# Layer 1's scan: y products of two heads interleaved by column tile of TensorE

## The chip, the core and the metric

The kernel runs on one core of one Trainium2 chip. The metric is the device time of one launch in microseconds (us). TensorE is PE in the rows (PEld its weight loads), VectorE is DVE, ScalarE is ACT, GpSimd is POOL.

## What is computed

The kernel runs four layers, each an attention-like part and a feed-forward part with a LayerNorm behind each, over 4 sequences of 1024 tokens and 128 features, all in fp32 here. The change lies in layer 1's first part, a state-space layer (Mamba-2 form) with 4 heads of 64 features and a state of 64:

```python
A_bar = jnp.exp(A[None, None, :] * dt)
Bu = Bh[:, :, :, None, :] * (dt[..., None, None] * xh[..., None])
_, states = jax.lax.associative_scan(_binary_op, (A_bar[..., None, None], Bu), axis=1)
y = jnp.einsum('bthpn,bthn->bthp', states, Ch).reshape(b, T, D_INNER)
y = y * jax.nn.silu(gate)
y = y @ w_out
return residual + y
```

## The kernel before, in words

Each of the eight parts is a function that gives every engine its own instruction stream; the engines meet only through semaphores, and a barrier ends each block. All DMA traffic of the scan's operands is over before the scan begins.

`layer1_attn` computes the recurrence by chunks of 128 tokens: 8 chunks, in each of them the 4 sequences one after another, so 32 items in all. The first and the last chunk are written out; chunks 1 to 6 are a loop on every engine. Two buffers alternate (`q = j % 2`). For one item, in the order of the data:

- POOL stages the item's inputs (`stage`, L1201 to L1204).
- PE `prepare`: running sums of the decay per head (L1241), the same as columns (L1242), the transposed inputs (L1244) and the Gram matrix B times C (L1245).
- DVE: the difference of sums (L1309), two small operations (L1310, L1312), then `finish` of the item two back (L1292, L1293, L1296), then `gm` and `hd` (L1315, L1317).
- ACT: three exponentials (L1276 `decay`, L1277, L1278 `into`). They wait for the small operations of DVE, and for L1296 of the item two back, whose buffer they overwrite.
- DVE: `hw` (L1321), which waits for ACT, and `mix` (L1323). POOL: `cs` (L1213).
- PE, the y products: for each head `hd` times `mix` (L1258, contraction over 128 partitions) and, onto the same sum, `state` times `cs` (L1259, contraction over 64 partitions). Head h writes feature block f = h // 2 at partitions 0 to 63 or 64 to 127 of the PSUM tile `res`. The output's first partition fixes the columns of the PE array that the product uses, its column tile. Then the product for the state's change, `delta` (L1260).
- PE `project` of the item before (L1232), which waits for that item's L1296; DVE adds the result to `x_tok` one item later (L1301).

PE runs ahead by one item: its order is `prepare(n+1)`, wait for `mix(n)` and `cs(n)`, y products of n, `delta(n)`, `project(n-1)`, `prepare(n+2)`.

In the rows a shape such as 128*64 names the part of the array that a PE instruction uses: 128 partitions of contraction by 64 columns. Each fp32 product appears as two weight loads and two matmul records ("x2").

Of the kernel before, what the change touches and what calls it, by code (L numbers as in the profile page):

```python
# [16 lines left out]
P = 128  # L17
# [957 lines left out]
def layer1_attn(nc, keep, a):  # L975

    DI, H, HD, DS, K = 256, 4, 64, 64, 4
    NC_ = S // P
    F2 = DI // P
# [4 lines left out]
    with ExitStack() as st:  # L984
# [11 lines left out]
        with ExitStack() as st2:  # L996
# [3 lines left out]
            with ExitStack() as st3:  # L1000
# [12 lines left out]
                with nc.Block() as block:  # L1013

                    @block.sync
                    def _(sp):
                        for dst, src in [(w_in[:], a["L1_attn_w_in"]), (scale[:], a["L1_attn_norm_scale_col"]),
                                         (w_out[:], a["L1_attn_w_out"].rearrange("(k p) d -> p k d", p=P)),
                                         (conv_w[:].rearrange("p f k -> p (f k)"), a["L1_attn_conv_w_cols"]),
                                         (conv_b[:], a["L1_attn_conv_b_cols"]),  # L1020
                                         (a_log[:], a["L1_attn_A_log"].rearrange("(o h) -> o h", o=1).broadcast_to([P, H])),
                                         (dt_bias[:], a["L1_attn_dt_bias"].rearrange("(o h) -> o h", o=1).broadcast_to([P, H]))]:
                            sp.dma_start(dst, src).then_inc(loaded, 16)
                        sp.wait_ge(loaded, 16 * 7)
# [131 lines left out]
        with ExitStack() as st2:  # L1156
# [6 lines left out]
            gm, mix = c2.sb("gm", [P, 2, P]), c2.sb("mix", [P, 2, H, P])  # L1163
            hd, hw = c2.sb("hd", [P, 2, DI]), c2.sb("hw", [P, 2, DI])
            cs = c2.sb("cs", [DS, 2, H, P])
            state = c2.sb("state", [DS, B, DI])
# [8 lines left out]
            yT = lambda q, f: res[:, q, f * P:(f + 1) * P]  # L1175
# [7 lines left out]
            def over_chunks(engine, part):  # L1183

                part(0, True, False)
                with engine.Fori(1, NC_ - 1) as ck:
                    part(ck, False, False)
                part(NC_ - 1, False, True)

            def back(ck, j, steps):  # L1190

                return (ck, j - steps) if j >= steps else (ck - 1, j - steps + B)

            with nc.Block() as block:
# [25 lines left out]
                @block.tensor  # L1220
                def _(pe):
                    pe.sem_inc(y_ready, B)
                    pe.sem_inc(mixed, 2)
                    pe.sem_inc(added, 2)
                    pe.sem_inc(gated, 2)
                    pe.wait_ge(zeroed, 1)

                    def project(ck, j):
                        pe.wait_ge(gated, ck * B + (j + 3))
                        pe.wait_ge(added, ck * B + (j + 1))  # L1230
                        for f in range(F2):
                            ins = nc.tensor.matmul(fin[:, j % 2, 0:D], ys[:, j % 2, f], w_out[:, f], start=(f == 0), stop=(f == F2 - 1))  # L1232
                        ins.then_inc(out_ready, 1)

                    def prepare(ck, j):

                        q = j % 2
                        pe.wait_ge(staged, (ck * B + j) * NS + NS)
                        pe.wait_ge(mixed, ck * B + (j + 1))
                        for h in range(H):  # L1240
                            nc.tensor.matmul(run[:, q, h], acol[:, j, h:h + 1].to_broadcast([P, P]), keep.upto[:], start=True, stop=True)  # L1241
                        nc.tensor.matmul(col(q), keep.upto[:], acol[:, j], start=True, stop=True)  # L1242
                        for f in range(F2):
                            nc.tensor.transpose(htok(q)[:, f * P:(f + 1) * P], hs[:, j, f], keep.ident[:])  # L1244
                        nc.tensor.matmul(gram(q), bs[:, j], cT[:, ds(ck * P + j * S, P)], start=True, stop=True).then_inc(sums, 1)  # L1245

                    def chunk(ck, first, last):
                        for j in range(B):
                            q = j % 2
                            if not (last and j == B - 1):  # L1250
                                prepare(ck if j < B - 1 else ck + 1, (j + 1) % B)
                            pe.wait_ge(mixed, ck * B + (j + 3))
                            pe.wait_ge(pool_mixed, ck * B + (j + 1))
                            pe.wait_ge(gated, ck * B + (j + 1))
                            for h in range(H):
                                f, o = divmod(h * HD, P)
                                out = yT(q, f)[o:o + HD]
                                nc.tensor.matmul(out, hd[:, q, h * HD:(h + 1) * HD], mix[:, q, h], start=True, stop=False)  # L1258
                                nc.tensor.matmul(out, state[:, j, h * HD:(h + 1) * HD], cs[:, q, h], start=False, stop=True)  # L1259
                            nc.tensor.matmul(delta(q), ts[:, j], hw[:, q], start=True, stop=True).then_inc(y_ready, 1)  # L1260
                            if not (first and j == 0):
                                project(*back(ck, j, 1))

                    prepare(0, 0)
                    over_chunks(pe, chunk)
                    project(NC_ - 1, B - 1)

# [1682 lines left out]
```

## Time and profile before

| what | value |
|---|---|
| time, median of 3 runs | 2999.46 us (2995.33 to 3003.55) |
| time of the profiled execution | 2995.95 us |
| its span (first to last instruction) | 2994.2 us |
| granted clock of TensorE, mean over the span | 0.909 of full speed |
| PE busy in the span | 2474.0 us (83%), 21337 matmul records |
| DVE busy | 1874.6 us (63%) |
| ACT busy | 1384.3 us (46%) |
| POOL busy | 480.0 us (16%) |
| the scan of layer 1 | first matmul of `prepare` at 1256.8 us, last add at 1465.4 us |

A granted clock of 1.00 is the 2.4 GHz level, 0.50 the 1.2 GHz level. Busy PE time is modelled: matmuls are pipelined, and a record that covers another one's tail counts as busy. "issue" as a releaser is time in which the engine waited for nothing that the profile shows.

### The profile page before, as it was taken

The numbers are of one execution on the slowest core, as the hardware profiler recorded it, in microseconds if no ns is written. First come the engines' busy times: TensorE is split into PE (matmuls) and PEld (weight loads), VectorE is DVE, ScalarE is ACT, GpSimd is POOL, SyncE is SP. The second block draws the span as 40 slices with busy tenths as digits, with TensorE's granted clock in tenths as the row PEclk, the third lists the DMA queues.
The fourth block names the chain that finished last, engine by engine and source line by source line (L and its number), as shares of the span: only waits on it lengthen the run. The fifth ranks groups of instructions, "written<-read, shape, count | busy, mean of one in ns | idle before, by whom it ended". The sixth has DMA issues, their size and how long they took to land. (4 is left out here: it accounts for less than half of the span.)

```text
span 2994.2 us, 64621 instructions
## 1 busy us (share of the span) xinstructions
PE 2474.0 (83%) x21337; PEld 1411.3 (47%) x21338; DVE 1874.6 (63%) x3715; ACT 1384.3 (46%) x2505; POOL 480.0 (16%) x749
## 2 busy tenths in 40 slices
PE   4599999999949995499677599999948982658996
PEld 2133333333336773266454455555525652425774
DVE  4799999999952334588625777777753336733223
ACT  2388888888813334511232377777722321102222
POOL 1222222222200000044200022222222030300000
PEclk8699999999979997699798999999969996758998
DMA  2211111111120000000050000000041110000000
GB/s 71 76 33 34 34 33 33 34 33 32 34 65 0 0 0 7 0 1 0 9 170 29 11 20 21 18 18 18 18 129 35 37 42 8 11 18 0 0 0 28
DMA packets 75128, 86.79 MB, mean 29 GB/s; under 512 B 8898, under 2 KB 49326, under 8 KB 74798
## 3 DMA queue, kind: packets, MB, share of 16 engines
q1 hardware_dynamic: 73006, 81.67, 9.3%
q0 software_dynamic: 2048, 4.20, 0.5%
q8 instruction: 38, 0.62, 0.1%
q14 instruction: 36, 0.29, 0.0%
HBM read 59.37 MB, written 18.09 MB: 26 GB/s over the span
## 5 line engine op out<-in xcount | busy, mean ns | idle before, releaser
L868 DVE TENSOR_REDUCE l0h_negmax<-l0h_s 128x1 f32<-128x1024 f32 x528 | 633.7, 1222 | 53.4 <-PE l0h_s L785 26.1
L855 ACT ACTIVATE l0h_pT<-l0h_s 128x512 f32<-128x512 f32 x1024 | 556.0, 594 | 167.3 <-PE l0h_s L793 167.2
L2132 DVE TENSOR_REDUCE l2a_negmax<-l2a_sc 128x1 f32<-128x1024 f32 x256 | 310.0, 1216 | 134.9 <-PE l2a_sc L2034 134.9
L2112 ACT ACTIVATE l2a_pT<-l2a_sc,l2a_negmax 128x1024 f32<-128x1024 f32 x256 | 285.7, 1116 | 111.8 <-DVE l2a_negmax L2132 111.8
L793 PE MATMUL l0h_s<-l0h_qs,l0h_ks 112*32 112x512 bf16 x4096 | 336.3, 389 | 0.0
L804 PE MATMUL l0h_mix<-l0h_pT,l0h_vs 128*32 128x256 f32 x4096 | 312.0, 381 | 0.0
L2034 PE MATMUL l2a_sc<-l2a_qT,l2a_kT 64*128 64x512 f32 x512 | 254.4, 615 | 1.8 <-issue 1.8
L2034 PE MATMUL l2a_sc<-l2a_qT,l2a_kX 64*128 64x512 f32 x512 | 252.6, 615 | 0.0
L785 PE MATMUL l0h_s<-l0h_ks,l0h_qs 32*128 32x512 bf16 x1056 | 208.8, 393 | 25.9 <-DMA l0h_qs<-l_query_parts 18.7
L431 DVE SCALAR_TENSOR_TENSOR x_tok<-l3fex_res,l3f_comb,x_tok 128x128 f32 x256 | 72.1, 345 | 182.6 <-PE l3fex_res L380 177.9
L747 POOL TENSOR_TENSOR l0h_qs<-l0h_diag,l0h_mcut 16x1024 bf16<-16x1024 bf16 x65 | 138.3, 2128 | 293.9 <-DVE l0h_mcut L878 288.4
L793 PEld LDWEIGHTS l0h_s<-l0h_qs,l0h_ks 112*32 112x32 bf16 x4096 | 99.2, 93 | 180.5 <-ACT l0h_pT L855 106.7
L431 DVE SCALAR_TENSOR_TENSOR x_tok<-l0fex_res,l0f_comb,x_tok 128x128 f32 x256 | 72.1, 344 | 157.9 <-PE l0fex_res L380 157.9
L380 PE MATMUL l3fex_res<-l3f_down,l3fex_hid 128*128 128x256 f32 (+1 forms) x768 | 170.1, 378 | 0.0
L785 PEld LDWEIGHTS l0h_s<-l0h_ks,l0h_qs 32*128 32x128 bf16 x1056 | 49.7, 91 | 246.3 <-issue 209.7
L380 PEld LDWEIGHTS l3fex_res<-l3f_down,l3fex_hid 128*128 128x128 f32 (+1 forms) x768 | 145.4, 189 | 31.9 <-issue 12.3
L1998 POOL TENSOR_TENSOR l2a_vs<-l2a_xv,l2a_share 128x128 f32<-128x128 f32 x256 | 102.1, 399 | 357.6 <-DVE l2a_share L2145 357.6
L2046 PEld LDWEIGHTS l2a_out<-l2a_pT,l2a_vs 128*32 128x32 f32 x4096 | 103.9, 109 | 97.3 <-issue 69.7
L409 ACT ACTIVATE l3fex_hid<-l3fex_raw,l3f_b_up 128x512 f32<-128x512 f32 (+1 forms) x96 | 65.8, 686 | 176.2 <-PE l3fex_raw L369 174.0
L409 ACT ACTIVATE l0fex_hid<-l0fex_raw 128x512 f32<-128x512 f32 x128 | 76.5, 598 | 148.6 <-PE l0fex_raw L369 148.6
L2046 PE MATMUL l2a_out<-l2a_pT,l2a_vs 128*32 128x128 f32 x4096 | 138.6, 276 | 1.0 <-POOL l2a_vs L1998 1.0
L380 PEld LDWEIGHTS l0fex_res<-l0f_w,l0fex_hid 128*128 128x128 f32 x1024 | 123.1, 192 | 27.0 <-issue 27.0
(636 smaller groups left out, 3942.7 us busy)
## 6 DMA issues: line engine op xcount, KB each, us to landing
l0h_qs<-l_query_parts SPq DMA_DIRECT2D x402, 32.0 KB
l2a_kX<-l2a_kT SPq DMA_DIRECT2D x64, 128.0 KB, 2.3
l0h_ks<-l_key_parts SPq DMA_DIRECT2D x268, 16.0 KB
l0h_ks<-l_key_parts SPq DMA_DIRECT2D x134, 32.0 KB
l1f_w<-in_L_ffn_e_W SPq DMA_DIRECT2D x1, 4096.0 KB
l1f_wg<-in_L_ffn_e_Wg SPq DMA_DIRECT2D x1, 4096.0 KB
l_query_parts<-l0p_parts SPq DMA_DIRECT2D x8, 384.0 KB, 2.5
l_key_parts<-l0p_parts SPq DMA_DIRECT2D x8, 384.0 KB, 2.4
```

The lines of the kernel that those rows point to most:

```text
L380: ins = nc.tensor.matmul(result(u % 2, j), hid[0:w.shape[0], u % 2, f, j * P:(j + 1) * P], w, start=(f == 0), stop=(f == nf - 1))
L409: nc.scalar.activation(hid[0:rows[f], u % 2, f], raw[0:rows[f], place], func, **kw).then_inc(hid_ready, 1)
L431: ins = nc.vector.scalar_tensor_tensor(out=keep.x_tok[:, ds(t * D, D)], in0=result(u % 2, j)[:, e * D:(e + 1) * D], scalar=comb[:, ds(t * ...
L785: ins = nc.tensor.matmul(s1[:, t % 2, o * GW:(o + 1) * GW], qs[group, r, t * P:(t + 1) * P], ks[group, r, o * GW:(o + 1) * GW], start=True ...
L793: ins = nc.tensor.matmul(s2[k * V1:(k + 1) * V1, o], ks[0:FULL, r, t * P + k * V1:t * P + (k + 1) * V1], qs[0:FULL, r, o * GW:(o + 1) * GW ...
L804: ins = nc.tensor.matmul(mix[k * V1:(k + 1) * V1, q, 0:QB], vs[:, q, t], pT[:, t % TR, k * QB:(k + 1) * QB], start=(t == 0), stop=(t == QT ...
L855: nc.scalar.activation(pT[:, t % TR, o * GW:(o + 1) * GW], s2[:, o], ACT.Exp, scale=INV).then_inc(exp_done, 1)
L868: nc.vector.tensor_reduce(negmax[:, q, 0, t:t + 1], s1[:, t % 2], AX.X, ALU.max, negate=True).then_inc(max_done, 1)
L2034: ins = nc.tensor.matmul(sc[:, slot, half * GW:(half + 1) * GW], keys, qT[rows, r], start=True, stop=True)
L2046: ins = nc.tensor.matmul(out[g * VP:(g + 1) * VP, half * P:(half + 1) * P], vs[:, i, j], pT[:, i, j * P:(j + 1) * P], start=(kt == 0 and h ...
L2112: nc.scalar.activation(pT[:, kt % RING], sc[:, slot], ACT.Exp, bias=negmax[:, slot:slot + 1], accum_out=total[:, kt % RING:kt % RING + 1]) ...
L2132: nc.vector.tensor_reduce(negmax[:, slot:slot + 1], sc[:, slot], AX.X, ALU.max, negate=True).then_inc(max_done, 1)
```

## The change

The eight y products of an item are the same eight products with the same operands, outputs and accumulation flags. They are issued in another order: for each feature block f first the `mix` products of its two heads, which lie on different column tiles, and then the `cs` products of these two heads. No wait, semaphore, buffer or other instruction changes.

```diff
-                            for h in range(H):
-                                f, o = divmod(h * HD, P)
-                                out = yT(q, f)[o:o + HD]
-                                nc.tensor.matmul(out, hd[:, q, h * HD:(h + 1) * HD], mix[:, q, h], start=True, stop=False)
-                                nc.tensor.matmul(out, state[:, j, h * HD:(h + 1) * HD], cs[:, q, h], start=False, stop=True)
+                            for f in range(F2):
+                                pair = [(f * (P // HD) + o, yT(q, f)[o * HD:(o + 1) * HD]) for o in range(P // HD)]
+                                for h, out in pair:
+                                    nc.tensor.matmul(out, hd[:, q, h * HD:(h + 1) * HD], mix[:, q, h], start=True, stop=False)
+                                for h, out in pair:
+                                    nc.tensor.matmul(out, state[:, j, h * HD:(h + 1) * HD], cs[:, q, h], start=False, stop=True)
```

On PE, in the first item of the scan, the stream of before reads as follows from the Gram matrix (L1245) over the y products to `delta` (L1260); the last two numbers are the output's partitions and columns:

```order
L1245 MATMUL l1s_mid<-l1a_cT,l1s_bs 128x128
L1258 MATMUL l1s_res<-l1s_mix,l1s_hd 64x128
L1259 MATMUL l1s_res<-l1s_cs,l1s_state 64x128
L1258 MATMUL l1s_res<-l1s_mix,l1s_hd 64x128
L1259 MATMUL l1s_res<-l1s_cs,l1s_state 64x128
L1258 MATMUL l1s_res<-l1s_mix,l1s_hd 64x128
L1259 MATMUL l1s_res<-l1s_cs,l1s_state 64x128
L1258 MATMUL l1s_res<-l1s_mix,l1s_hd 64x128
L1259 MATMUL l1s_res<-l1s_cs,l1s_state 64x128
L1260 MATMUL l1s_res<-l1s_hw,l1s_ts 64x256
```

The kind of product, and with it the shape on the array, changes between any two neighbours. The changed kernel has at the same place (its `cs` product is L1260, its `delta` L1261):

```order
L1245 MATMUL l1s_mid<-l1a_cT,l1s_bs 128x128
L1258 MATMUL l1s_res<-l1s_mix,l1s_hd 64x128 x2
L1260 MATMUL l1s_res<-l1s_cs,l1s_state 64x128 x2
L1258 MATMUL l1s_res<-l1s_mix,l1s_hd 64x128 x2
L1260 MATMUL l1s_res<-l1s_cs,l1s_state 64x128 x2
L1261 MATMUL l1s_res<-l1s_hw,l1s_ts 64x256
```

Four pairs of one kind stand in the place of eight alternating products. The other 31 items are changed in the same way, and nothing moves on another engine.

## Rows read from the trace of the kernel before

**Rows 1.** The page: the span of the profiled execution

```profile
span 2994.2 us, 64621 instructions
```

**Rows 2.** Busy time by engine, most of the scan: PE, PEld, DVE, ACT, POOL, clock, DMA

```profile
1290.00:1440.00 150.00, 143.76 (x885) 92.24 (x883) 126.20 (x343) 28.93 (x72) 69.31 (x125) 1.00 0.00 0
```

**Rows 3.** Waits, 1270 to 1455 us: us in total, times, longest

```profile
ACT l1s_decay L1276 <- DVE l1s_state L1296: 150.6, 30, 8.8
...
DVE l1s_hw L1321 <- ACT l1s_into L1278: 27.9, 30, 1.0
...
PE l1s_res L1258 <- DVE l1s_mix L1323: 6.2, 24, 0.3
...
DVE l1s_gap L1309 <- PE l1s_mid L1245: 4.2, 1, 4.2
```

**Rows 4.** Timeline of one item in the loop: start us, us, engine, line

```profile
1351.57 1.75 DVE L1323 TENSOR_TENSOR l1s_mix<-l1s_decay,l1s_gm 128x512 f32<-128x512 f32 x1
...
1353.38 0.43 PE L1258 MATMUL l1s_res<-l1s_mix,l1s_hd 128*64 128x128 f32 x2 [0.25 <-DVE l1s_mix L1323]
...
1353.74 0.19 PEld L1259 LDWEIGHTS l1s_res<-l1s_cs,l1s_state 64*64 64x64 f32 x2 [0.17 <-issue]
...
1355.45 0.41 DVE L1296 TENSOR_TENSOR l1s_state<-l1s_res,l1s_state 64x256 f32<-64x256 f32 x1
...
1356.03 0.63 ACT L1276 ACTIVATE l1s_decay<-l1s_gap 128x512 f32<-128x512 f32 x1 [4.92 <-DVE l1s_state L1296]
...
1356.84 0.71 PE L1232 MATMUL l1s_fin<-l1a_w_out,l1s_ys 128*128 128x128 f32 x4
...
1357.39 1.06 PE L1241 MATMUL l1s_run<-upto,l1s_acol 128*128 128x128 f32 x8
...
1357.70 1.75 DVE L1323 TENSOR_TENSOR l1s_mix<-l1s_decay,l1s_gm 128x512 f32<-128x512 f32 x1
...
1358.29 0.28 PE L1242 MATMUL l1s_mid<-l1s_acol,upto 128*128 128x4 f32 x2
```

**Rows 5.** PE timeline in layer 2: 16 products on four column tiles, and what follows

```profile
1901.64 1.08 PE L2046 MATMUL l2a_out<-l2a_pT,l2a_vs 128*32 128x128 f32 x32
1902.66 0.44 PE L2055 MATMUL l2a_side<-ident,l2a_outT 128*128 128x128 f32 x2
```

**Rows 6.** Timeline of the scan's first items

```profile
1260.29 2.07 PE L1241 MATMUL l1s_run<-upto,l1s_acol 128*128 128x128 f32 x8
...
1263.04 0.79 PE L1245 MATMUL l1s_mid<-l1a_cT,l1s_bs 64*128 64x128 f32 x2
1265.36 0.69 PE L1258 MATMUL l1s_res<-l1s_mix,l1s_hd 128*64 128x128 f32 x2 [1.53 <-DVE l1s_mix L1323]
...
1270.29 1.11 PE L1260 MATMUL l1s_res<-l1s_hw,l1s_ts 128*64 128x256 f32 x2
1271.34 1.99 PE L1241 MATMUL l1s_run<-upto,l1s_acol 128*128 128x128 f32 x8
...
1274.17 1.15 DVE L1309 TENSOR_SCALAR l1s_gap<-l1s_run,l1s_mid 128x128 f32<-128x128 f32 x4 [4.18 <-PE l1s_mid L1245]
```

**Rows 7.** Timeline of the scan's last item, y products

```profile
1456.80 0.43 PE L1258 MATMUL l1s_res<-l1s_mix,l1s_hd 128*64 128x128 f32 x2 [1.75 <-DVE l1s_mix L1323]
...
1461.26 1.11 PE L1260 MATMUL l1s_res<-l1s_hw,l1s_ts 128*64 128x256 f32 x2
```

**Rows 8.** Busy time by engine and clock, columns as in rows 2

```profile
1457.40:1464.00 6.60, 6.29 (x21) 3.13 (x20) 2.02 (x7) 0.00 (x0) 0.00 (x0) 0.50 0.00 0
1265.00:1272.80 7.80, 7.44 (x25) 4.04 (x26) 4.22 (x11) 1.21 (x3) 3.94 (x9) 0.50 0.00 0
...
1644.00:1656.00 12.00, 8.24 (x49) 6.42 (x50) 11.17 (x22) 4.47 (x8) 0.00 (x0) 1.00 0.00 0
...
2568.00:2580.00 12.00, 8.87 (x40) 6.64 (x40) 11.87 (x15) 0.00 (x0) 7.17 (x6) 0.86 0.00 0
```

**Rows 9.** PE timeline of the last two stretches of rows 8: waits ahead of PE

```profile
1647.38 1.13 PE L1755 MATMUL l1c_sc<-l1f_kblk,l1c_qT 128*128 x4 [1.24 <-ACT l1c_qT L1802]
...
2569.38 0.46 PE L2661 MATMUL l3c_y<-l3a_v,l3c_z 128*128 128x128 f32 x2 [2.00 <-DVE l3c_z L2709]
```

## The prediction

> **What bounds the scan now.** I read the busy times by stretch first. In most of the scan PE is busy 143.76 of 150 us at the full clock, DVE 126.20 [rows 2], so at first sight PE sets the pace and every PE saving would pay. The view of waits says otherwise. There DVE waited for PE once in 30 items, for 4.2 us; DVE waited for ACT's `into` 30 times, 27.9 us in all; and PE waited for DVE's `mix` 24 times, 6.2 us in all [rows 3]. PE waits for DVE in each item, and DVE never for PE, the one start-up case apart. The timeline of one item shows the ring that sets the pace. `mix` begins at 1351.57 and the next one at 1357.70: 6.13 us per item. Between them DVE does its own work up to L1296, which ends at 1355.86; ACT's `decay` starts 0.17 us later, after a wait of 4.92 us for it; when ACT has finished, DVE goes on to `hw` and `mix` [rows 4]. The wait for `into` is 27.9/30 = 0.93 us per item. This ring runs from DVE to ACT and back to DVE. PE is in it only by having `prepare` and the y products of two items before ready in time, and it has. PE hangs on the ring with 0.25 us to spare ahead of its y products [rows 4]: a near tie, which is why PE looks full.
>
> **The change part by part.** Nothing is added or removed. The eight y products are reordered, so two things can change, both on PE alone.
>
> *Fewer changes of shape.* Now a y product costs 0.36 us from start to start (1353.38 to 1353.74), with 0.17 us of "issue" ahead of its weight load. Neighbours of one shape, the four products of L1241, take (1358.29 - 1357.39)/4 = 0.225 us each with the same 128 output columns [rows 4]. So a change of shape costs about 0.135 us. Eight products in four pairs save four of them: 0.54 us per item.
>
> *Overlap of column tiles.* The trace of before has no neighbours of 64 columns on two column tiles. The nearest rows are 16 products in layer 2, each with 128 output columns, on four tiles of 32: 1902.66 - 1901.64 = 1.02 us, 0.064 us each [rows 5], against 0.225 on one tile. With two tiles I take half as much overlap, 0.128 us each. A pair then costs 2 x 0.128 + 0.135 = 0.39 us where it costs 0.72 now, and an item saves 4 x 0.33 = 1.3 us. The bounds are 0.54 us (no overlap at all) and 1.3 us; I take 1.3, as the layer 2 rows show overlap of column tiles plainly.
>
> The Trainium skill, TensorE: Matmul & The Clock Gate, Part 3, speaks against that value: a weight load overlaps matmuls in flight only where the row group differs, and in a pair it is the same. By that rule the pair would save only the change of shape, 0.54 us per item instead of 1.3. The layer 2 rows above, four tiles in one row group at 0.064 us per product, don't bear it out.
>
> *What of it reaches the end.* In the loop: nothing. y and `delta` of an item are wanted by L1292 two items later, long ready, and by PE's own `project`, which also waits for L1296. L1296 ends at 1355.86 and `project` starts at 1356.84 [rows 4]: 0.98 us, some 0.9 of it free. So of 1.3 us about 0.9 moves `project` and `prepare` forward and turns up as a longer wait ahead of the y products, 0.25 + 0.9 = 1.15 us; 0.4 becomes a new wait of `project` for L1296. Behind `project` only `prepare(n+2)` is queued, and it would still start 0.9 us earlier than now. The cover for all this is the ring of 6.13 us; without it the edit would be worth 32 x 1.3 us (a rival below).
>
> At the start: here PE is what DVE waits for. The y products of item 0 run at the 1.2 GHz level (clock 0.50 from 1265.0 to 1272.8 [rows 8]), 1265.36 to 1270.29, 0.616 us each; `prepare(2)` stands behind them, and DVE waits 4.18 us for it, until 1274.17 [rows 6]. At this clock a product without change of shape takes about 0.45 us (twice 0.225). With overlap a pair costs 0.45 + 0.06 for the second tile's offset + 0.16 for the change of shape = 0.68 us in place of 1.23; four pairs save 2.2 us. `prepare(2)` would start at 1269.1; at the low clock it takes 1263.83 - 1260.29 = 3.54 us [rows 6], so it ends at 1272.7 where now it ends at 1274.1, partly at the full clock: 1.4 us earlier. Without overlap the y products save 4 x 0.16 = 0.6 us, and `prepare(2)` ends some 0.6 us earlier. From item 3 on DVE paces itself, and the gain is kept.
>
> At the end: behind the last `mix` nothing hides the y products. They take 1456.80 to 1461.26, 4.46 us [rows 7], mostly at 0.50 [rows 8]. With overlap: four pairs at 0.68 = 2.7 us if the clock is low from their start, 2.4 if as now; gain 1.7 to 2.0 us, I take 1.7. Without overlap 0.6 us.
>
> The sum: 1.4 + 1.7 = 3.1 us, bounds 1.2 and 3.5. On the profiled execution: span 2994.2 [rows 1] to 2991.1, time 2995.95 to 2992.8. The median of the runs shown is 3.5 us above the profiled one, so the forecast is 2999.5 - 3.1 = 2996.4 us. About 0.3% (9 us) is what a measurement of this kernel can tell from no change; the three runs alone differ by 8 us. So: no change that can be seen.
>
> **The rivals.**
>
> *1. PE does set the pace, and its saving comes through.* For it: PE's busy share in the scan [rows 2] and a slack of only 0.25 us per item. Against it: DVE does not wait for PE in the loop, and 24 waits of PE for `mix` [rows 3]. Price: at most 32 x 1.3 = 42 us, 2958 us; with the smaller saving 32 x 0.54 = 17 us, 2982 us.
>
> *2. No overlap, only fewer changes of shape.* For it: a 64-column tile is not what layer 2 shows. The waits move less; the gain is 0.6 + 0.6 = 1.2 us, 2998.3 us. The time can't tell it from my forecast, the trace can.
>
> *3. The clock falls: slower.* PE gets emptier, 1.15 us of wait in one piece and 0.4 in another, 4.6 us of work in 6.13. Where PE stood still for 1.75 us ahead of the last y products [rows 7] the clock was at 0.50 right after [rows 8], and in layer 3's scan, with a wait of 2.00 us [rows 9] and PE busy 8.87 of 12 us, it is 0.86 in the mean [rows 8]. Against it: in layer 1's second part, with a wait of 1.24 us [rows 9] and PE busy only 8.24 of 12 us, it stayed at 1.00 [rows 8]. An item at the low clock would need 2.7 (y) + 1.05 (`delta`) + about 1.1 (`project`, twice its 0.55 pitch from 1356.84 to 1357.39) + 3.54 (`prepare`) = 8.4 us of PE, 2.3 us more than the ring's 6.13. PE then works without a pause, as it did for 7.4 us from 1265.36 until the clock rose, about one item. So each fall costs about 2.3 us. It decides from five or six falls on (12 us, less the 3.1 gained); a fall in every third item, 10 in all, gives 3019 us.
>
> The same page of the Trainium skill, in The HAM clock gate, says that the default clock is the low one and that activity releases it. Both trace stretches agree with that in kind, and the time would be that of rival 3 if this kernel's waits were long enough.
>
> **How the numbers follow.** Hidden saving with overlap, 2996.4 us: 0.70. Hidden saving without overlap, 2998.3 us: 0.18. Saving comes through: 0.05. Clock falls often enough to be seen: 0.07. The first two are "same": 0.88; faster 0.05, slower 0.07. For the range: the first two cases hold 0.88 and lie 2 us apart; their spread comes from where the clock's rises and falls fall in later stages when everything starts 3 us earlier, which the three runs of before show as -4.1 to +4.1 us around the median. That gives 2990 to 3003 us.
>
> **What the profile would show.** Right: `mix` to `mix` in the loop still 6.13 us; PE's wait for `mix` up from 0.25 to about 1.1 us per item; a small wait of `project` for L1296; "issue" ahead of the y products' weight loads four times an item and not eight; a pair of products about 0.39 us from the next; clock 1.00 through the loop; DVE's one wait for PE down from 4.18 to about 2.8 us; y products of the last item about 2.7 us. Pairs at about 0.58 us would show rival 2, `mix` to `mix` under 6 us rival 1, and stretches at 0.50 inside the loop rival 3. The prediction is wrong if some wait in the DVE to ACT ring hangs on PE after all, or if PE's emptier stream costs it the clock.

## The result: slower by 0.24%

| kernel | median | runs | ratio to the kernel before |
|---|---|---|---|
| before | 2999.46 us (2994.87 to 3003.70) | 9 | |
| changed | 3007.45 us (3003.21 to 3008.88) | 9 | 1.0024, 95% interval 1.0014 to 1.0034 |

The forecast was 2996.4 us and "the same". The measured 3007.45 us lies above its range of 2990 to 3003 us, on the side of rival 3. The profiled execution of the changed kernel took 3007.45 us; the page has its span, against 2994.2 us [rows 1]:

```profile
span 3005.7 us, 64621 instructions
```

The scan explains most of this. From the start of the first `mix` to the end of the last add it took 201.8 us before and 211.6 us changed, 9.8 of the 11.5 us between the two spans; the other 1.7 us lie half ahead of it and half behind it, where nothing was changed. The medians of nine runs each are 8.0 us apart. Line numbers after the y products are one higher than before: `cs` product L1260, `delta` L1261, `gap` L1310, `mix` L1324.

The same stretch as [rows 2] shows what differs. The columns are PE, PEld, DVE, ACT, POOL, clock, DMA:

```profile
1290.00:1440.00 150.00, 128.56 (x828) 87.13 (x828) 118.72 (x322) 27.93 (x71) 63.68 (x115) 0.81 0.00 0
...
1325.20:1338.70 13.50, 13.50 (x61) 9.38 (x60) 9.40 (x25) 2.41 (x6) 5.54 (x10) 0.50 0.00 0
1338.80:1352.40 13.60, 10.47 (x86) 6.79 (x85) 11.31 (x32) 2.41 (x6) 5.53 (x10) 1.00 0.00 0
```

The mean clock is 0.81, not 1.00, and it is a mixture: a stretch at 0.50 in which PE is busy without a pause, then one at 1.00 in which it has pauses. Eight such falls of the clock to 0.50 begin between 1294 and 1438 us; a ninth, at 1465.1 us, comes 2.5 us before the last `mix` and acts on the end of the scan alone. In the view of waits (1290 to 1452 us) DVE now waits for PE, where [rows 3] had one such wait in all:

```profile
PE l1s_res L1258 <- DVE l1s_mix L1324: 14.6, 13, 1.2
...
DVE l1s_gap L1310 <- PE l1s_mid L1245: 10.8, 10, 1.7
```

An item at the full clock, to be read beside [rows 4], goes nearly as the prediction said:

```profile
1343.38 1.75 DVE L1324 TENSOR_TENSOR l1s_mix<-l1s_decay,l1s_gm 128x512 f32<-128x512 f32 x1
...
1345.19 0.20 PEld L1258 LDWEIGHTS l1s_res<-l1s_mix,l1s_hd 128*64 128x64 f32 x4 [1.23 <-DVE l1s_mix L1324]
1345.19 0.44 PE L1258 MATMUL l1s_res<-l1s_mix,l1s_hd 128*64 128x128 f32 x4 [1.04 <-DVE l1s_mix L1324]
...
1345.56 0.20 PEld L1260 LDWEIGHTS l1s_res<-l1s_cs,l1s_state 64*64 64x64 f32 x4 [0.17 <-issue]
...
1347.80 0.71 PE L1232 MATMUL l1s_fin<-l1a_w_out,l1s_ys 128*128 128x128 f32 x4 [0.50 <-DVE l1s_state L1297]
...
1349.51 1.75 DVE L1324 TENSOR_TENSOR l1s_mix<-l1s_decay,l1s_gm 128x512 f32<-128x512 f32 x1
```

A pair starts 0.37 us before the next (1345.19 to 1345.56), as long as one product took before; even the four weight loads of a pair fit into 0.20 us. PE waits 1.04 us for `mix` and 0.50 us in front of `project`; the ring still takes 6.13 us. What follows a fall is seen in the two waits of DVE for PE that the stretch at 0.50 causes:

```profile
1331.37 1.14 DVE L1310 TENSOR_SCALAR l1s_gap<-l1s_run,l1s_mid 128x128 f32<-128x128 f32 x4 [0.98 <-PE l1s_mid L1245]
1339.10 1.14 DVE L1310 TENSOR_SCALAR l1s_gap<-l1s_run,l1s_mid 128x128 f32<-128x128 f32 x4 [1.51 <-PE l1s_mid L1245]
```

The sum of the scan, from the starts of the 32 `mix` in each profile (us):

| part | before | changed | difference |
|---|---|---|---|
| first to fourth `mix` | 20.48 | 20.71 | +0.2 |
| fourth to last `mix` | 170.96 | 182.49 | +11.5 |
| last `mix` to end of last add | 10.36 | 8.39 | -2.0 |

### The profile page after: what moved, and what is told of

It is laid out like the page before. It is cut to its first block and busy times, and to the rows that moved or that the text cites. A ratio compares the mean times of both kernels' runs of the same rounds, so it can differ in the third digit from the quotient of the medians.

```text
span 3005.7 us, 64621 instructions
## 1 busy us (share of the span) xinstructions
PE 2463.9 (82%) x21337; PEld 1414.9 (47%) x21338; DVE 1875.3 (62%) x3715; ACT 1383.7 (46%) x2505; POOL 479.9 (16%) x749
## 5 line engine op out<-in xcount | busy, mean ns | idle before, releaser
L380 PEld LDWEIGHTS l0fex_res<-l0f_w,l0fex_hid 128*128 128x128 f32 x1024 | 123.2, 192 | 26.8 <-issue 26.8
```

Of the source, the lines that this page charges most:

```text
L380: ins = nc.tensor.matmul(result(u % 2, j), hid[0:w.shape[0], u % 2, f, j * P:(j + 1) * P], w, start=(f == 0), stop=(f == nf - 1))
```

## The experiments

Two theories were set against each other. "Clock": PE gets so empty that its clock falls, and at the low clock PE is slower than the ring. "Order": the new order, or the new wait of `project` for L1297, costs something by itself. Ratios are to the kernel before, measured beside each.

| run | median us | ratio, 95% interval | first to fourth `mix` | fourth to last | end |
|---|---|---|---|---|---|
| e1_fill4 | 2993.65 | 0.9981 (0.9972 to 0.9990) | 20.5 | 170.9 | 7.9 |
| e2_one_tile | 2996.21 | 0.9988 (0.9980 to 0.9997) | 20.0 | 170.9 | 9.1 |
| e3_last_only | 2998.66 | 0.9995 (0.9986 to 1.0004) | 24.9 | 170.9 | 8.4 |
| e4_slow_ring | 3069.42 (one run) | | 26.8 | 236.6 | 10.8 |
| e5_fill2 | 2994.01 | 0.9988 (0.9979 to 0.9997) | 21.4 | 171.9 | 6.9 |
| e6_ends | 2990.70 | 0.9969 (0.9956 to 0.9981) | 18.1 | 170.9 | 6.4 |
| e7_warm | 2986.61 | 0.9953 (0.9939 to 0.9966) | 16.2 | 170.9 | 6.4 |
| e8_before_again | 3001.68 (one run) | | 24.95 | 170.9 | 10.8 |
| e9_warm_before | 2989.15 | 0.9969 (0.9958 to 0.9980) | 17.2 | 170.9 | 8.7 |
| e10_changed_again | 3005.95 (one run) | | 20.7 | 182.5 | 8.4 |

**e1: give PE the work back that the overlap took.**

```diff
+                            pe.wait_ge(gated, ck * B + (j + 1))
+                            for _ in range(4):
+                                nc.tensor.matmul(res[:, q, 0:P], keep.upto[:], keep.ident[:], start=True, stop=True)
                             pe.wait_ge(mixed, ck * B + (j + 3))
                             pe.wait_ge(pool_mixed, ck * B + (j + 1))
-                            pe.wait_ge(gated, ck * B + (j + 1))
```

The four dummy products write into the result tile, which the y products then overwrite; the wait for `gated`, which says that this tile is free, therefore moves ahead of them.

> The changed order, plus four dummy products per item (128 x 128 weights, 128 columns, into the result tile that the y products overwrite) that PE runs where it now waits for mix. Theory 'clock' (the changed order makes PE so empty that its clock falls, and every fall makes DVE wait for PE): the dummies fill about 0.9 us of the 1.1 us wait, the clock stays at 1.00 in the loop, mix to mix is 6.13 us in every item, no wait of DVE for PE after the first one; the scan takes about 198 us (mix 0 to last add) against 201.8 before and 211.6 changed, time about 2996 us. Rival 'order' (the new order or the new wait of project costs by itself): more PE work can't help, DVE still waits for PE in about one item of three, time 3007 us or more.

The row of the loop (columns as above):

```profile
1290.00:1440.00 150.00, 138.23 (x1082) 98.37 (x1083) 126.21 (x344) 28.92 (x72) 69.11 (x125) 1.00 0.00 0
```

Clock 1.00, the loop part back to 170.9 us, no wait of DVE for PE after the fourth item. The order of the y products and the wait of `project` (still 0.4 us) are those of the changed kernel. "Order" falls; the 11.5 us were the clock's. The kernel with 128 useless products is faster than the changed one, and than the one before (ratio 0.9981, an interval that excludes 1).

**e2: less emptying, on one column tile.** The y products in pairs of heads 0 and 2, then 1 and 3:

```diff
-                            for f in range(F2):
-                                pair = [(f * (P // HD) + o, yT(q, f)[o * HD:(o + 1) * HD]) for o in range(P // HD)]
+                            for o in range(P // HD):
+                                pair = [(f, f * (P // HD) + o, yT(q, f)[o * HD:(o + 1) * HD]) for f in range(F2)]
...
```

(The loops over the pair follow, with `start` on the first product of a column tile alone; the diff is against the changed kernel.)

> Pairs of one kind as in the changed kernel, but the two products of a pair lie on the same column tile (heads 0 and 2, then 1 and 3), so only the change of shape between neighbours is saved, not the overlap. Theory 'clock': a pair takes about 0.58 us against 0.37 changed and 0.72 before; PE waits about 0.8 us per item for mix; no or at most one or two falls of the clock in the loop; time within 3 us of before. If half the change's emptiness is already enough, some falls and 3001 to 3004 us. Rival 'order': a cost that comes with the order and not with the overlap shows here in full, 3007 us.

```profile
1345.61 0.65 PE L1258 MATMUL l1s_res<-l1s_mix,l1s_hd 128*64 128x128 f32 x4 [0.82 <-DVE l1s_mix L1326]
1346.19 0.65 PE L1261 MATMUL l1s_res<-l1s_cs,l1s_state 64*64 64x128 f32 x4
```

```profile
1290.00:1440.00 150.00, 130.00 (x882) 94.91 (x882) 126.20 (x349) 28.99 (x73) 67.75 (x124) 1.00 0.00 0
```

A pair takes 0.58 us and PE waits 0.82 us for `mix`, both as expected; no fall in the loop. So the change of shape is worth 0.14 us a pair, the overlap of tiles another 0.21 us. Between e2 and the changed kernel it is this second part that tipped the clock.

**e3: the changed order in the last item alone.** `if last and j == B - 1:` the changed loops, `else:` those of before.

> The changed order in the last of the 32 items alone, the order of before in all others. Theory 'clock': mix to mix stays 6.13 us in the loop, clock 1.00 in it; from the start of the last mix to the last add 8.4 us in place of 10.4; span 2 us below before, time about 2997.5 us, which these rounds can hardly tell from 2999.5. Rival 'order': the tail gains nothing, or loses.

The end took 8.4 us as expected. But the start took 24.9 us, 4.4 us more than in the profile of before, with the same instructions. That was a surprise, and led to e8.

**e4: PE waits, without overlap.** The order of before; DVE works longer:

```diff
...
                                 nc.vector.tensor_scalar(gap[:, q, h], run[:, q, h], col(q)[:, h:h + 1], 0.0, ALU.subtract, ALU.min)
+                            for h in range(H):
+                                nc.vector.tensor_scalar(again[:, q, h], run[:, q, h], col(q)[:, h:h + 1], 0.0, ALU.subtract, ALU.min)
```

> The order of before, and DVE does its four L1309 operations twice in each item, the second time into a tile that nobody reads, so that the DVE to ACT ring takes about 7.26 us per item in place of 6.13 and PE waits about 1.4 us for mix in one piece, longer than in the changed kernel (1.1 us), with no overlap of column tiles. If the length of PE's wait is what lets the clock fall, it falls here as well, at least as often as every third item. If it takes the overlapped y products as well, the clock stays 1.00 in the loop. Either way the time rises by 32 x 1.13 = 36 us to about 3035 us; with falls, PE has 1.4 us of slack to absorb them and the rise would be little more.

It took 3069.42 us in its one run, twice the rise that was expected (69 in place of 36 us). Two of its stretches (columns as above):

```profile
1270.00:1375.00 105.00, 105.00 (x369) 65.08 (x368) 62.54 (x180) 12.05 (x30) 28.70 (x54) 0.50 0.00 0
1380.00:1500.00 120.00, 108.62 (x571) 69.90 (x570) 98.63 (x285) 19.27 (x48) 44.30 (x80) 0.86 0.00 0
```

In the first, PE is busy in 105.00 of 105 us and the clock stays at 0.50: eleven items in a row take about 10.3 us each, paced by PE. In the second the clock is up, PE waits up to 1.2 us for `mix`, and seven falls come between 1393 and 1487 us. So a wait of about this length lets the clock fall without any overlap of tiles; and unbroken PE work does not bring it back for certain.

**e5: half the filling.** As e1 with `range(2)`.

> As e1 with two dummy products per item in place of four: PE still waits about 0.65 us for mix in each item. Theory 'clock': less filling, so either none or a few falls of the clock in the loop; with none the scan is as long as e1's (about 200 us) and the time about 2994 us; each fall adds 0.3 to 2.9 us as in the changed kernel (13.5 us for eight falls). Rival 'order' has been refuted by e1 in the loop; it would need the loop of e5 to show waits of DVE for PE at clock 1.00.

```profile
1290.00:1440.00 150.00, 128.58 (x969) 89.13 (x968) 125.56 (x339) 29.01 (x73) 68.97 (x124) 0.98 0.00 0
```

Two falls, worth 0.4 and 0.6 us of the loop, mean clock 0.98 from 1290 to 1440 us. With four, two and no dummies the falls in the loop are 0, 2 and 8: a dose and its effect. The median is that of e1.

**e6 and e7: the two ends of the scan.** e6: `range(12 if (first and j == 0) or (last and j == B - 1) else 4)`. e7 has also, in the block of the convolution ahead of the scan, where PE stands still, six products into an unused tile `warm`:

```diff
...
+                    @block.tensor
+                    def _(pe):
+                        pe.wait_ge(conv_ready, (B - 1) * F2)
+                        for _ in range(6):
+                            nc.tensor.matmul(warm[:], keep.upto[:], keep.ones[:], start=True, stop=True)
```

> As e1, with 12 dummies in place of 4 in the first and in the last item, where PE waits longest (1.5 us at the low clock, 1.8 us beyond the four dummies). Theory 'clock': at the end the clock stays at 1.00 over the last y products: last mix to last add falls from 8.4 to about 6.5 us. At the start the 12 dummies take 5.4 us at the low clock against a wait of 1.5 us, so they delay the first y products by about 2 us more than e1's four, unless the clock rises earlier by them. Net within 2 us of e1. If the clock's fall at the end does not hang on PE's wait, the end stays 8.4 us.

> As e6, plus six products of 512 columns into an unused PSUM tile that PE runs during the last convolution, some 8 us before the scan begins, where it would stand still. Theory 'clock': the scan starts at 1.00, prepare of items 0 and 1 takes 2.0 us each in place of 3.5, DVE's waits for PE at item 2 (4.2 us before) go, first mix to fourth mix takes 15 to 16 us in place of 20.5, time 5 us below e1, about 2989 us. If the clock is low again by the time the scan begins (a pause of 1.5 us lies between the blocks), as e6.

e6 did better at the start than expected: the clock rose at 1264.6 us, before the first y products had run, and the first four `mix` took 18.1 us. Its end took 6.4 us. e7 has the clock up before the scan begins; one row from there to the end of the loop, and two of its PE timeline at the start, against 2.07 us for L1241 and 3.54 us for `prepare` [rows 6]:

```profile
1252.00:1440.00 188.00, 173.16 (x1347) 123.30 (x1345) 155.22 (x423) 39.39 (x93) 85.52 (x158) 1.00 0.00 0
```

```profile
1245.58 8.18 PE L1100 MATMUL l1d_warm<-ones,upto 128*128 128x512 f32 x12 [30.11 <-DVE l1d_conv L1126]
1255.39 1.16 PE L1248 MATMUL l1s_run<-upto,l1s_acol 128*128 128x128 f32 x8 [1.63 <-DVE l1s_state L1294]
```

The pause of 1.63 us between the blocks did not bring the clock down. Scan: 193.5 us in place of 201.8. At 2986.61 us, ratio 0.9953, e7 beats both kernels.

**e8 and e10: both kernels a second time.**

> The kernel before, unchanged, looked at a second time. In e3, whose first 31 items are those of before, the clock rose 9 us later after the scan's start than in the first profile of before, and the first four mix took 24.9 us in place of 20.5; in e4 it stayed low for 110 us of unbroken PE work. If the time of the rise varies from run to run with the same instructions, this profile shows another one, and the time differs from the first by as much; if it is the code, it is the 20.5 us of the first profile.

> The changed kernel a second time, unchanged. Theory 'clock': the falls come from the code and recur: seven to nine falls in the loop, loop part (fourth to last mix) 180 to 184 us against 170.9, though single falls may lie elsewhere. If the first profile was an unlucky one, fewer than four falls and a loop part under 177 us.

The kernel before, with no instruction changed, now shows (columns as above):

```profile
1265.00:1281.80 16.80, 16.80 (x59) 9.90 (x58) 7.82 (x19) 2.41 (x6) 5.68 (x10) 0.50 0.00 0
1282.00:1440.00 158.00, 151.76 (x929) 96.82 (x929) 131.31 (x362) 31.34 (x78) 69.51 (x126) 1.00 0.00 0
```

In its first profile the clock was low up to 1272.8 us [rows 8]; here it stays low 9 us longer, DVE waits for PE at two items and not at one (4.93 and 3.70 us), and the start takes 24.95 in place of 20.48 us. Scan 206.7 us, span 3000.0 us. So the kernel before has at least two outcomes at the start of this scan, 4.5 us apart, beside a range of 8.8 us over its nine runs. Against this profile the changed scan is 4.9 us longer, not 9.8. The changed kernel repeated itself: eight falls in the loop, scan 211.5 us, and each of the 31 steps from one `mix` to the next within 0.03 us of its first profile, so the falls come at the same items.

**e9: e7's ends on the order of before.**

> The order of before, with e7's six products ahead of the scan and its 12 dummies in the first and the last item, none in the others. It parts what e7 gained into the clock at the scan's two ends and the interleaving. Theory 'clock': the start is worth the same as in e7 (first to fourth mix about 16.2 us in place of 20.5 to 25), the loop stays 6.13 us per item, and the last item's y products take 2.9 us at the full clock in place of e7's 1.5, so the end takes about 7.9 us; span about 1.5 us above e7, time about 2988 us. If the interleaving has a share of its own beyond these 1.5 us, the time is over 2991 us.

2989.15 us. Start 17.2, end 8.7 us: 3.3 us of scan behind e7, not 1.5. By the ratios some two thirds, by the medians (10.1 of 13.4 us) three quarters of e7's gain come without the interleaving, from the clock at the two ends. Of the 3.3 us, 2.3 lie at the end: there the y products take 2.88 us in place of 1.47, and the 12 dummies, which start later, run 0.9 us past the end of `mix` and hold the y products up. The runs of e7 and e9 were not made side by side, so the split is rough.

## Why the prediction was wrong

*What bounds the scan: right.* At 1.00 the ring takes 6.13 us in the changed kernel too, and in every experiment but e4, which lengthened it.

*Cost of the reorder on PE: right in kind, a little small.* 1.3 us per item was forecast, four pairs at 0.37 in place of 0.72 us save 1.4 us; the change of shape at 0.135 us was confirmed (0.14, e2). The second product of a pair is free. The rule of the Trainium skill (TensorE: Matmul & The Clock Gate, Part 3) that loads overlap matmuls only across row groups, which would have given 0.54 us, does not fit: two column tiles in one row group load side by side, the four loads of a pair in the first 0.20 us of its products (1345.19).

*"In the loop: nothing": this step failed.* It held for the waits (1.04 us ahead of the y products, forecast 1.15; 0.50 ahead of `project`, forecast 0.4), but not for the time, as it took the clock of 1.00 as given. The 11.5 us of the loop are rival 3, which was named and given 0.07. What I set against it was a stretch of layer 1's second part, where PE was busy only 8.24 of 12 us and kept 1.00 [rows 8]. By the profile's busy time that stretch is emptier than the changed scan at 1.00 (10.47 of 13.60 us), which lost the clock. So busy time in the profile does not rank stretches by their risk of a fall. What the rows did show, and I read too lightly: a wait of 1.75 us in this very scan ended in 0.50 [rows 7, 8], and the change takes the wait from 0.25 to over 1 us in every item of the loop that runs at 1.00.

*The price of a fall: too high.* I put 8.4 us for an item at the low clock and one item per fall: 2.3 us. Measured, such an item takes 7.7 us (1273.24 to 1280.96, y products to y products), 1.6 above the ring, with 0.62 us and not 0.68 for a pair; but of the eight falls four cost 0 to 0.4 us, as the clock was back within an item and PE's slack took them, and four cost 2.7 to 2.9 us, as it stayed down for two items. Mean 1.4 us. Rival 3's example of ten falls, 3019 us, lies 12 us too high.

*The start: gain given back, in this pair of profiles.* The y products of item 0 took 2.5 us in place of 4.9, as forecast. `prepare(2)` came earlier as forecast (1.4; DVE's wait for it fell from 4.18 to 2.49 us, 1.7). But the clock came up a whole item later, as this row of the changed kernel shows against [rows 8], and DVE waited another 1.92 us at the next item, 0.2 us worse in all:

```profile
1266.00:1280.50 14.50, 14.28 (x67) 9.24 (x67) 9.06 (x24) 2.41 (x6) 6.64 (x14) 0.50 0.00 0
```

I had taken the rise as due after one item of unbroken PE work. e8 and e4 refute that also for the order of before. So it is not shown that the order made the rise late: in e8 the kernel before had it late as well, and its start then took 24.95 us, 4.2 more than the changed kernel's 20.7 in both of its profiles. The Trainium skill, TensorE: Matmul & The Clock Gate, The HAM clock gate, has the low clock as the default that activity releases. In e4 105.00 of 105 us of busy time by the profile did not release it.

*The end: right.* Forecast 1.7 us, measured 2.0 (y products 2.5 us, forecast 2.7); e3 with the same end took 8.4 us as well.

*The spread.* I put the three runs' spread down to later stages. e8 shows 4.5 us of it at the start of this scan.

What stays open: what exactly in PE's work decides over fall and rise. The experiments show the dose (e1, e5, changed), that a wait of 1.1 us suffices without overlap (e4, one run), and that a smaller saving is safe (e2); no quantity in the profile was found that ranks all of them.

## What to carry to other kernels

An engine that waits is not only idle: where TensorE is just ahead of the ring that sets the pace, making its part shorter can cost it the clock, and at half speed it becomes the bound. Before shortening TensorE's work off the critical path, ask what it will do in the time that it gains; either the freed time must buy something, or the shortening belongs only where nothing hides it (here the first and the last item; in the last one alone, e3, it took 2 us off the scan, too little to be told from no change in the time). A stage that begins after TensorE has stood still can pay the low clock at its most serial part. Here six products into an unused tile ahead of it, and twelve in its first and its last item, were worth about 10 us with the order of before (e9); the reordering by itself cost 8.

## What the runs showed of the hardware

- At the clock of 1.00, two fp32 products on the two 64-column tiles, of one shape and next to each other, take 0.37 us together; on one tile 0.58 us; with a change of shape between them 0.72 us.
- With PE busy in 105.00 of 105 us the granted clock stayed at the 1.2 GHz level (e4). Unbroken work alone did not bring it up. In e7, where six products of 512 columns ran ahead of the scan from 1245.58 us on, it was up by 1252.0 us, and it stayed up over the pause of 1.63 us that followed them.
- The same instructions had the clock low up to 1272.8 us in one execution and up to 1281.8 us in another (before, e8), 4.5 us of scan; what decides between the two is open.
